# Eight-core graph layers: filler matmuls taken out, normalisation on one engine, products reordered

## The diff under test

The 24 zero matmuls and their source go. All eight tiles of the first layernorm are normalised on ScalarE, where GpSimd did four. The order on TensorE in the opening changes: transposes, the last blocks' grams and all first products are placed anew, and a degree sum takes the high parts of its row first and waits for the low parts only behind them. Products 1, 3 and 4 open with 3, 4 and 3 tiles that leave their last two blocks for later (two tiles before). In the columns of product 2 the matmuls with low parts of Z come behind all those with high parts. The eight HV products rotate through three PSUM banks, before through two. ScalarE's copies of HW move behind the split of G.

```diff
+        HV_BANKS = Y_BANKS[0:3]
...
-            pool.wait_ge(ln_shift, 1)
-            for t in tiles(1):
-                nc.gpsimd.tensor_scalar(xn[:, t, :], x_in[:, t, :], rstd[:, t:t + 1], shift[:, t:t + 1],
-                                        ALU.mult, ALU.add).then_inc(xn_pool, 1)
...
             adjacency_hi(0)
             normalise(0, x_in, tiles(0)[:3])
             adjacency_hi(1)
-            normalise(0, x_in, tiles(0)[3:])
+            normalise(0, x_in, range(3, M - 1))
             adjacency_hi(2)
+            normalise(0, x_in, range(M - 1, M))
+            adjacency_hi(3)
             transposed(0, psW[2])
-            adjacency_hi(3)
-            transposed(1, psW[3])
             adjacency_hi(4)
             adjacency_hi(5)
-            g_to_sbuf(0)
+            transposed(1, psW[3])
             adjacency_hi(6)
             adjacency_hi(7)
+            g_to_sbuf(0)
             g_to_sbuf(1)
-            hw_to_sbuf(0)
-            hw_to_sbuf(1)
             act.wait_ge(root_in_ready, 1)
             nc.scalar.activation(root[:, :], root_in[:, :], ACT.Sqrt).then_inc(root_ready, 1)
             act.wait_ge(z_scale, 1)
             for k in range(M):
                 act.wait_ge(g_copied, k // Q + 1)
                 split_hi(0, k, G[:, k, :], zw0[:, k:k + 1])
-            hw_to_sbuf(2)
-            hw_to_sbuf(3)
+            for i in range(Q):
+                hw_to_sbuf(i)
...
             def split_degrees(r):
 
+                others = [k for k in range(M) if k != r]
                 pe.wait_ge(at_hi, r + 1)
-                pe.wait_ge(at_lo, r + 1)
-                others = [k for k in range(M) if k != r]
-                for part in (ATh, ATl):
-                    for k in others:
-                        nc.tensor.matmul(deg_ps[:, r:r + 1], part[:, r, k, :], ones_16[:, :],
-                                         start=(part is ATh and k == others[0]), stop=False)
+                for k in others:
+                    nc.tensor.matmul(deg_ps[:, r:r + 1], ATh[:, r, k, :], ones_16[:, :], start=(k == others[0]), stop=False)
                 pe.wait_ge(zd_hi, r + 1)
                 nc.tensor.matmul(deg_ps[:, r:r + 1], AZh[:, r, :], ones_16[:, :], start=False, stop=False)
+                if r < M - 1:
+                    pe.wait_ge(at_lo, r + 1)
                 pe.wait_ge(zd_lo, r + 1)
-                nc.tensor.matmul(deg_ps[:, r:r + 1], AZl[:, r, :], ones_16[:, :], start=False, stop=True).then_inc(degrees, 1)
-
-            def keep_clock_up(ps, n):
-
-                for _ in range(n):
-                    nc.tensor.matmul(ps[:, :], ident_bf[:, :], idle_src[:, :], start=True, stop=True)
+                nc.tensor.matmul(deg_ps[:, r:r + 1], AZl[:, r, :], ones_16[:, :], start=False, stop=False)
+                pe.wait_ge(at_lo, r + 1)
+                for k in others:
+                    last = nc.tensor.matmul(deg_ps[:, r:r + 1], ATl[:, r, k, :], ones_16[:, :], start=False,
+                                            stop=(k == others[-1]))
+                last.then_inc(degrees, 1)
...
             def hv_products(t):
 
-                if t >= 2:
-                    pe.wait_ge(hv_copied, t - 1)
+                if t >= 3:
+                    pe.wait_ge(hv_copied, t - 2)
                 pe.wait_ge(w_lo, 1)
                 pe.wait_ge(hT_lo, t // Q + 1)
-                h, l, ps = hTh[:, node_tile(t)], hTl[:, node_tile(t)], psY[t % 2][:, :]
+                h, l, ps = hTh[:, node_tile(t)], hTl[:, node_tile(t)], HV_BANKS[t % 3][:, :]
...
             def column_of_product(k):
 
                 for t in range(M):
-                    product(2, t, [k])
+                    if k == 0:
+                        bank_free(2, t)
+                    h, l = adjacency(2, t, k)
+                    pe.wait_ge(z_hi, z_ready(2, k))
+                    nc.tensor.matmul(y_tile(2, t), h, Zh[0][:, k, :], start=(k == 0 and t % 2 == 0), stop=False)
+                    nc.tensor.matmul(y_tile(2, t), l, Zh[0][:, k, :], start=False, stop=False)
+                for t in range(M):
+                    h, l = adjacency(2, t, k)
+                    pe.wait_ge(z_lo, z_ready(2, k))
+                    nc.tensor.matmul(y_tile(2, t), h, Zl[0][:, k, :], start=False, stop=False)
 
             pe.wait_ge(ident_made, 3)
-            pe.wait_ge(consts, 5)
-            keep_clock_up(psW[0], 6)
+            pe.wait_ge(consts, 4)
             pe.wait_ge(w0_ready, 2)
             gram_of([wcat[0][:, i, :] for i in range(NB[0])], gram_bank(0)).then_inc(gram, 1)
-            keep_clock_up(psW[0], 7)
             adjacency_gram(0)
-            keep_clock_up(psW[0], 1)
             batch_total(0)
-            keep_clock_up(psW[0], 4)
             adjacency_gram(1)
-            keep_clock_up(psW[0], 1)
             batch_total(1)
-            keep_clock_up(psW[0], 2)
             adjacency_gram(2)
-            keep_clock_up(psW[0], 2)
             batch_total(2)
-            pe.wait_ge(xn_act, Q)
-            norm_transposes(0, psW[2])
             adjacency_gram(3)
             split_degrees(0)
             adjacency_gram(4)
             batch_total(3)
-            pe.wait_ge(xn_pool, Q)
-            norm_transposes(1, psW[3])
+            pe.wait_ge(xn_act, Q)
+            norm_transposes(0, psW[2])
             split_degrees(1)
             adjacency_gram(5)
-            keep_clock_up(psW[0], 1)
             batch_total(4)
+            pe.wait_ge(xn_act, M)
+            norm_transposes(1, psW[3])
+            adjacency_gram(6)
             split_degrees(2)
-            adjacency_gram(6)
-            for t in tiles(0):
-                first_products(t)
             adjacency_gram(7)
             split_degrees(3)
             batch_total(5)
             split_degrees(4)
-            for t in tiles(1):
+            for t in range(M):
                 first_products(t)
             second_products(0)
             split_degrees(5)
...
-            for t in (0, 1):
-                product(1, t, range(M - 2))
-            for t in (0, 1):
-                product(1, t, range(M - 2, M))
-            for t in range(2, M - 2):
-                product(1, t, range(M))
-            product(1, M - 2, range(Q))
-            pe.wait_ge(xn_act, Q + 1)
+            def product_behind(p, head, last):
+
+                for t in range(head):
+                    product(p, t, range(M - 2))
+                for t in range(head):
+                    product(p, t, range(M - 2, M))
+                for t in range(head, last):
+                    product(p, t, range(M))
+
+            product_behind(1, 3, M - 2)
+            product(1, M - 2, range(Q + 2))
+            pe.wait_ge(xn_act, M + 1)
             pe.wait_ge(xn_dve, 1)
-            pe.wait_ge(xn_pool, Q + 1)
+            pe.wait_ge(xn_pool, 1)
             norm_transposes(2, psW[0])
-            product(1, M - 2, range(Q, M))
+            product(1, M - 2, range(Q + 2, M))
             product(1, M - 1, range(M))
             hv_products(0)
...
-            for p in (3, 4):
-                for t in (0, 1):
-                    product(p, t, range(M - 2))
-                for t in (0, 1):
-                    product(p, t, range(M - 2, M))
-                for t in range(2, M):
-                    product(p, t, range(M))
+            product_behind(3, 4, M)
+            product_behind(4, 3, M)
...
-            normalise(x2, tiles(1)[1:3])
             dve.wait_ge(z_scale, 3)
             hv_lo(0)
+            normalise(x2, tiles(1)[1:3])
             hv_lo(1)
+            hv_lo(2)
             transposed_lo(3, psW[1])
-            for t in range(2, M):
+            for t in range(3, M):
                 hv_lo(t)
             dve.wait_ge(dve_step, n_ev)
```

More of the change, by code:

```diff
@@ L92, in build @@
         ones_rows_bf = sb("ones_rows_bf", [5, P], BF16)
-        idle_src = sb("idle_src", [P, 4 * P], BF16)
         seed = sb("seed", [P, 1])
@@ L323, in hv_to_sbuf @@
                 act.wait_ge(hv_ps, t + 1)
-                nc.scalar.activation(HV[:, t, :, :].rearrange("p v f -> p (v f)"), psY[t % 2][:, :], ACT.Copy,
+                nc.scalar.activation(HV[:, t, :, :].rearrange("p v f -> p (v f)"), HV_BANKS[t % 3][:, :], ACT.Copy,
                                      scale=wback1[:, :]).then_inc(hv_copied, 1)
-            act.wait_ge(consts, 5)
+            act.wait_ge(consts, 4)
             nc.scalar.activation(first_root[:, :], seed[:, :], ACT.Sqrt)
@@ L378, in _ @@
                 hv_to_sbuf(t)
+                act.wait_ge(hv_copied, t + 1)
+                split_hi(2, t, HV[:, t, 0, :], c2[:, :])
                 if t == 2:
                     transposed_hi(3, psW[1])
-                act.wait_ge(hv_copied, t + 1)
-                split_hi(2, t, HV[:, t, 0, :], c2[:, :])
             for p, s in ((3, c3), (4, c4)):
@@ L607, in _ @@
             hv_products(3)
-            pe.wait_ge(xn_act, Q + 2)
+            pe.wait_ge(xn_act, M + 2)
             pe.wait_ge(xn_dve, 2)
```

(3 more changed lines are left out.)

## What the kernel has to compute

```python
h = relu(layernorm(x))
L = -(dinv[:, None] * A * dinv[None, :])     # A: adj without its diagonal, dinv = deg ** -0.5
T1 = L @ h
T2 = 2 * (L @ T1) - h
x = x + h @ W[0] + T1 @ W[1] + T2 @ W[2] + bias
h = relu(layernorm(x))
# adj, adj^2, adj^3 applied to h, twice with the same adj, each with its own weights
x = x + h @ w[0] + sum_k (adj^k @ h) @ (w[k] + w[k + 3])        # k = 1, 2, 3
```

## Where the time went without the edit

| | |
|---|---|
| time, median of 3 runs | 102.71 us (102.41 to 102.83) |
| profiled execution, its own time | 103.48 us |
| span of its slowest core (core 4) | 101.8 us; the cores 98.5 to 101.8 us |
| mean granted TensorE clock | 0.983 on cores 3 and 4, 1.000 on the others |
| busy on core 4: PE, DVE, ACT, POOL | 88.9, 60.4, 39.2, 20.2 us |
| zero matmuls (L442) | 24, 9.3 us busy |

### Profiler output for the unedited kernel

One profiled execution on the slowest core, in us unless ns is written; L12 is line 12 of the kernel. 1 busy time (PEld: TensorE's weight loads), 2 busy tenths in 40 slices (PEclk: granted clock), 3 DMA queues, 4 the chain that ended last, 5 costly groups with the idle time before them and its releaser, 6 DMA issues.

```text
span 101.8 us, 3063 instructions; the slowest of 8 cores (98.5 to 101.8 us)
## 1 busy us (share of the span) xinstructions
PE 88.9 (87%) x1264; PEld 75.3 (74%) x1264; DVE 60.4 (59%) x224; ACT 39.2 (39%) x81; POOL 20.2 (20%) x43
## 2 busy tenths in 40 slices
PE   0939896879979899999999978999699999999990
PEld 0213555679866799886998926876499999999990
DVE  2323389996996893888998772402278654442221
ACT  6000094877681930036202283737445422210000
POOL 2020067224250089400002016103300000000000
PEclk9999999975999999999999999999999999999999
DMA  2899999910000000000000000000000000002111
GB/s 67 164 293 304 309 322 320 330 35 0 3 6 0 0 0 6 0 6 0 3 0 10 0 0 6 0 0 0 0 10 0 0 6 0 6 0 69 44 48 52
DMA packets 3038, 6.16 MB, mean 61 GB/s; under 512 B 336, under 2 KB 1616, under 8 KB 3024
## 3 DMA queue, kind: packets, MB, share of 16 engines
q1 hardware_dynamic: 3024, 5.97, 19.5%
HBM read 5.44 MB, written 0.52 MB: 59 GB/s over the span
## 4 chain that ended last, share of the span: by engine, by line
PE 55%; DVE 20%; ACT 12%; DMA 5%; issue 3%; POOL 1%; SPq 0%; DVEq 0%; ACTq 0%
PE psW L500 7%; PE psW L497 6%; PE psW L498 6%; DMA w_in<-in_L_gnn_Ws_dram 5%; ACT ATh L290 4%; PE psT L497 4%; PE psT L500 4%; PE psT L498 4%; ACT Zh L308 3%; DVE ATl L725 3%; PE psT L398 3%; PE psW L442 3%; PE psY L497 3%; PE psY L500 3%; PE psY L498 3%
## 5 line engine op out<-in xcount | busy, mean ns | idle before, releaser
L500 PE MATMUL psW<-Zl,ATh 128*128 128x128 f16 x152 | 26.5, 219 | 1.5 <-DVE Zl L735 1.5
L497 PE MATMUL psW<-Zh,ATh 128*128 128x128 f16 x152 | 26.6, 219 | 0.6 <-ACT Zh L308 0.6
L498 PE MATMUL psW<-Zh,ATl 128*128 128x128 f16 x152 | 26.6, 219 | 0.0
L500 PEld LDWEIGHTS psW<-Zl,ATh 128*128 128x128 f16 x152 | 14.9, 98 | 2.2 <-DVE Zl L735 2.2
L497 PE MATMUL psT<-Zh,ATh 128*128 128x128 f16 x92 | 16.1, 219 | 0.0
L500 PE MATMUL psT<-Zl,ATh 128*128 128x128 f16 x92 | 16.1, 219 | 0.0
L498 PE MATMUL psT<-Zh,ATl 128*128 128x128 f16 x92 | 16.1, 219 | 0.0
L497 PEld LDWEIGHTS psW<-Zh,ATh 128*128 128x128 f16 x152 | 14.9, 98 | 1.3 <-ACT Zh L308 0.9
L498 PEld LDWEIGHTS psW<-Zh,ATl 128*128 128x128 f16 x152 | 14.9, 98 | 0.3
L290 ACT ACTIVATE ATh<-A,scale 128x1024 f16<-128x1024 f32 x8 | 9.0, 1142 | 7.6 <-DVE scale L693 7.6
L442 PE MATMUL psW<-idle_src,ident_bf 128*128 128x512 bf16 x24 | 9.3, 516 | 2.6 <-ACT ident_bf L330 2.6
(11 more groups left out here) (176 smaller groups left out, 183.6 us busy)
## 6 DMA issues: line engine op xcount, KB each, us to landing
A<-in_adj_dram SPq DMA_DIRECT2D x8, 512.0 KB, 10.9
x_in<-in_x_dram SPq DMA_DIRECT2D x2, 256.0 KB, 4.0
out_dram<-result SPq DMA_DIRECT2D x8, 64.0 KB, 1.6
w_in<-in_L_gnn_weight_dram SPq DMA_DIRECT2D x1, 448.0 KB, 14.4
w_in<-in_L_gnn_Ws_dram SPq DMA_DIRECT2D x1, 192.0 KB, 4.8
bias_b<-in_L_gnn_bias_dram SPq DMA_DIRECT2D x1, 64.0 KB, 14.0
```

Of the source, the lines that this page charges most:

```text
L497: nc.tensor.matmul(y_tile(p, t), h, z[:, k, :], start=first, stop=False)
L498: nc.tensor.matmul(y_tile(p, t), l, z[:, k, :], start=False, stop=False)
L500: last = nc.tensor.matmul(y_tile(p, t), h, zl[:, k, :], start=False, stop=(k == M - 1 and (p != 2 or t % 2 == 1)))
```

## Measured

Faster: a run takes 0.58% less time than it did.

The changed kernel takes 102.19 us (median of 20 runs, 101.75 to 102.85) against 102.91 us for the kernel before in the same session. The ratio is 0.9942 with a 95% interval of 0.9916 to 0.9968: faster by 0.6%. The profiled execution took 101.92 us; its slowest core, core 5, spans 99.9 us, and the cores lie between 97.2 and 99.9 us.

The account below looks back on a forecast made before the run. Until 33 us a chain across engines was taken to bound the kernel, then a nearly dense TensorE. 102.7 - 1.0 (zeros) - 0.8 (GpSimd) - 0.7 (later waits) + 1.3 (clock) = 101.5 us, range 99.8 to 103.6.

Parts of the forecast that it names:

- the sign: For the whole kernel: faster, with chance 0.57; within half a per cent 0.15, slower 0.28.
- the later part: Behind 33 us, TensorE's waits for low parts, 1.5 us in all; half should stay won, a gain of 0.7 us.
- The clock: Opening: without the filler, TensorE at the lower level in part of the first 25 us, a charge of 1.3 us.
- My strongest way to slower: TensorE at the lower level through all eight grams, 3.1 us on the chain, first products behind: about 104.3 us.
- The earlier first gram: Opening: seven zero matmuls stand on the chain ahead of the first block's gram; 1.0 us estimated as pure delay.
- GpSimd's normalisation: Opening: it overlaps a VectorE piece of 1.37 us, later 0.60 us; with GpSimd silent, 0.8 us expected back.
- ScalarE's four more tiles: First layernorm: about 1.5 us more ScalarE work, claimed to lie mostly inside its idle time.
- the wider opening of the second product: Behind 33 us: mostly moves its wait to the transposes, said to wait on normalised tiles for 0.4 us already.

## Looking back

### Why the forecast had the sign and missed the sizes

I forecast 101.5 us, a gain of 1.2 us; the measured gain is 0.7 us. The main cause of the outcome is two effects of opposite sign. Behind the first adjacency product the kernel wins 1.96 us (65.87 to 63.91 us in the median of the cores); with that part of the change alone it took 101.06 us, 1.8% less than before. Ahead of the first product it loses 1.05 us, because TensorE runs its float32 products at the lower clock level: with the zero matmuls put back and six more in the wait ahead of those products the kernel took 100.66 us, 2.3% less than before.

My sum had the opening at a gain of 0.5 us (1.0 for an earlier start and 0.8 for GpSimd, less 1.3 for the clock) and the later part at a gain of 0.7 us. The opening came out 1.55 us worse and the later part 1.26 us better. That the total landed near the forecast, and on its side, is luck: two errors of that size nearly cancelled.

**The clock: the step that failed.** I charged 1.3 us for TensorE at the lower level "in part of the first 25 us", priced from the grams of the blocks. Measured from each core's first gram to its first adjacency product, the opening grew by 2.40 us (22.05 to 24.45 us); with the zeros back and six more in the wait it is 22.15 us. So 2.3 of the 2.4 us go with the missing filler and the lower level, nearly twice the term. The grams do take about 1.0 us on six of the eight cores to the last one, but they carry little of it: from the first gram to the last low part of the adjacency it is 0.54 us more (18.84 to 19.38 us). Most lies behind. There the new order sets all first products and the second products of two tiles in one run of 20 float32 records. That run takes 5.14 us on the slowest core, 4.55 us on another where the granted clock fell to 0.56, and 2.90 us on the one core that kept the upper level. The lag from the last low part to the first product grew from 3.21 to 5.03 us.

My strongest way to slower had named this: all eight grams at the lower level, 3.1 us for them on the chain, and the first products behind. On six cores all eight grams did run at that level, but the time was not near its 104.3 us, since the grams cost the chain 0.54 us and not 3.1. Its sum also gave no term for the first products: 102.7 less the three gains plus 3.1 is 103.3 us, and the last 1.0 us was not worked out.

**The earlier first gram: about right.** I took 1.0 us as what the zeros ahead of the first gram had delayed. The first gram starts at 8.52 instead of 9.42 us, 0.90 us earlier, in a pair of traces; in four traces with the zeros in the old order it lies between 8.89 and 9.77 us.

**GpSimd's normalisation: the piece shrank, the time did not come.** I put 0.8 us down for the VectorE piece that took 1.37 us beside GpSimd's normalisation. It takes 0.60 us now, but nothing of that is left at the first product: with the clock held up by zeros, the changed opening takes 22.15 us from first gram to first product, the old one 22.05 us. The trace of the kernel before, core 4, shows the piece and the normalisation:

```profile
13.50 2.83 POOL L242 TENSOR_SCALAR xn<-x_in,rstd,shift 128x128 f32<-128x128 f32 x4 [6.50 <-DVE shift L663]
...
15.97 1.37 DVE L716 SCALAR_TENSOR_TENSOR ATl<-A,scale,ATh 128x256 f16<-128x256 f32 x1 [0.19 <-ACT ATh L290]
```

The normalisation ends 0.36 us into the piece; three masked copies by GpSimd, of 0.29 us each, follow within it. On two of the eight cores the like piece took 0.47 us, so there was less to win there. And I had counted ScalarE's four more tiles as lying in idle time: they stand ahead of a high part for which VectorE now waits 0.59 us.

The Trainium skill, "SBUF — State Buffer", section "SBUF: two separate sides", says that VectorE and GpSimd share one port pair as an exclusive lock, which a VectorE instruction with two inputs from SBUF takes against a GpSimd instruction that reads SBUF. This case's trace fits that, at 1.37 against 0.60 us.

**Not the zeros alone.** With only the 24 zeros taken out of the kernel before it took 104.77 us, 1.4% more. With the same 24 put back into the changed kernel it took 102.48 us, where the changed kernel without them stands at 102.19 us in its own session: the ratios to the kernel before, 0.9974 and 0.9942, have intervals that overlap. Where TensorE is at the upper level, the change also lengthens a wait for the last block's maximum, just ahead of the float32 run, from at most 1.0 us to about 1.3 us on most cores. With the 24 zeros back the clock fell or stood at the lower level in that run on five of eight cores. Filling that wait as well brought the run to 2.9 us on all cores.

**The later part: right in kind, sized too small.** I expected 0.7 us, half of the waits of 1.5 us for low parts, because the wider opening of the second product would move its wait to the transposes, which I read as waiting on normalised tiles for 0.4 us already. Both readings were wrong. TensorE's timeline of the kernel before, core 4, has the transposes' two waits:

```profile
16.38 0.66 PE L392 MATMUL psW<-ident,xn 128*128 128x128 f32 x4 [0.36 <-ACT xn L284]
...
55.50 0.63 PE L392 MATMUL psW<-ident,xn 128*128 128x128 f32 x4 [0.19 <-POOL xn L267]
```

The 0.4 us are the first layernorm's, in the opening. Those of the second layernorm waited 0.2 us, and after, at their later place, no wait of theirs is listed. The waits for low parts were not at the second product either: all four lie in the third. The chain of the kernel before, core 4, shows where the longest, 1.0 us, sat:

```profile
60.59 0.58 DVE xn L668 x2
61.17 0.30 DVE Zl L735
61.52 0.23 PE psW L500
```

TensorE stood in the first column of the third product until VectorE, busy with two normalisations, made the first low part. High parts first in the columns alone took the stretch of the HV products from 13.04 to 11.87 us; three banks alone left it at 13.04 us. The longer openings of the last two products moved nothing: from the last HV matmul to the last matmul both kernels take 28.39 us.

With the measured sizes the sum is a gain of 0.90 and 1.96 us less 2.40 us, 0.5 us; medians over cores do not add up exactly, and the measured times differ by 0.7 us.

### What to carry to other kernels

Before filler matmuls are taken out, price at the lower clock level all TensorE work that the next engine waits for, the dense runs above all, and look where in the order it stands. In the old order the missing filler cost 2.37 us ahead of the last low part; in the new order 0.54 us there and 1.8 us behind it. A reordering that lengthens a wait ahead of dense work may need filler in that wait. Here a wait of the bottleneck engine was won by putting work that is ready between the two halves of a product; a buffer more won nothing while the operand came late. And before a wait in a list is priced, look up at what time it stands.

### What the runs showed of the hardware

The granted-clock column read 1.00 for whole openings in which TensorE ran at its lower level: on the slowest core after, 1.00 in all slices, with grams of 1.01 to 1.06 us where 0.62 us is the upper level. A fall is in the record on some cores (0.56 on core 0), while a clock that had not risen yet is not; the durations decide. The Trainium skill, "TensorE: Matmul & The Clock Gate", section "Seeing it yourself", warns that these events have been observed to be unreliable; this trace agrees, with the 1.00 beside 1.06 us. The same page, section "What's actually happening", says that "the default state is throttled, and activity releases the throttle"; the runs agree, since without the zeros the first gram takes about 1.03 us on every core, and in the kernel before, behind its first 13 zeros, 0.62 to 0.64 us on five cores and 1.06 us on three.

In one execution of the changed kernel a wait of 1.3 us ahead of the float32 products let the clock fall on core 0 (run of 4.55 us) and not on core 4 (2.90 us). What decides it stays open.
